# A first mixture's router taken in two halves, and sixteen scatters of the third moved past the end of its attention

### What does this kernel compute?

```python
x = x + tanh(g_ffn[1]) * L1_ffn(layernorm(x), router_w, w_gate, w_up, w_down, sh_gate, sh_up, sh_down, sh_gate_w)
x = x + tanh(g_ffn[2]) * L2_ffn(...)      # 2 of 16 experts, two shared ones (hidden width 256 together)
x = x + tanh(g_xattn[3]) * L3_xattn(...)  # 8 heads over the channels of each batch
x = x + tanh(g_ffn[3]) * L3_ffn(...)      # 4 of 16 experts, one shared (hidden width 128)
```

### Which lines change?

The first mixture's front stops after 8 batches (`ahead`). The other 8 are turned and routed one in each of the first 8 chunks of the shared expert, through `bank[6]` and a strip of `row_space`; the sums of the shared expert rotate over two banks in all three mixtures. The choice and placement of layer 1 are done in two groups of 8 batches: `choosing(0)` and `placing(0)` in chunks 0 to 9, `choosing(1)` and `placing(1)` from chunk 10, with an exponential of its own for each group on ACT. In all three mixtures DVE does the `shared_add`s ahead of `shared_hidden(n)` within a chunk. In the channel heads 32 instead of 48 scatters are issued, and the third mixture's POOL queue begins with the other 16. The diff, cut to its core:

```diff
@@ channel_heads
-            scatters = [(t, i) for t in range(LAST) for i in range(4)]
-            scatter_in = {13: 6, 14: 6, 15: 6, 16: 10, 17: 10, 18: 10}
+            scatter_in = {13: 6, 14: 6, 15: 6, 16: 6, 17: 4, 18: 4}
-                sent = iter(scatters)
+                sent = itertools.product(range(LAST), range(4))
@@ mixture
-            s_GU, s_XT, s_Y = bank[0:3], bank[7], bank[4:7]
-            count_at, pace = {1: (6, 2), 2: (2, 5), 3: (2, 4)}[layer]
+            s_GU, s_XT, s_Y = bank[0:3], bank[7], bank[4:6]
+            groups, starts, count_at, pace = {1: (((0, 8), (8, NB)), (0, 10), (5, 14), 2),
+                                              2: (((t0, NB),), (0,), (2,), 5), 3: (((t0, NB),), (0,), (2,), 4)}[layer]
+            ahead = NB // 2
+            late_xT = row_space[:, 7 * D:8 * D].rearrange("p (c q) -> p c q", c=C)
+            front_x = lambda b: xT[:, b % 2] if b < ahead else late_xT
+            front_T = lambda b: bank[4 + b % 2] if b < ahead else bank[6]
+            front_L = lambda b: bank[b % 2][:, 0:R] if b < ahead else bank[6][:, D:D + R]
@@ pool
-                pool.wait_ge(placed, 2)
-                for t in range(t0, NB):
+                for t in range(t0 - late // k, NB):
+                    if t in [g[0] for g in groups]:
+                        pool.wait_ge(placed, 2 * [g[0] for g in groups].index(t) + 2)
                     for i in range(k):
                         pool.indirect_dma_start(...)
@@ pe
                 def route_turn(b):
                     pe.wait_ge(normed, b + 1)
-                    if b >= 2:
+                    if b > ahead:
+                        pe.wait_ge(taken, b)
+                    elif 2 <= b < ahead:
                         pe.wait_ge(f_xT, b - 1)
...
-                    for b in range(-1, NB):
-                        if b + 1 < NB:
+                    for b in range(-1, ahead):
+                        if b + 1 < ahead:
                             route_turn(b + 1)
                         if b >= 0:
                             logits(b)
-                    pe.wait_ge(taken, NB)
+                    pe.wait_ge(taken, ahead)
...
-                        if i == 0 and t >= 3:
-                            pe.wait_ge(sh_added, t - 2)
+                        if i == 0 and t >= 2:
+                            pe.wait_ge(sh_added, t - 1)
...
                         if i == min(1, pieces - 1) and p + 1 < NB // 2:
                             turn_pair(p + 1)
+                    if not fronted and n < NB - ahead:
+                        route_turn(ahead + n)
+                    if n in count_at:
+                        count(count_at.index(n))
                     if n >= 2:
                         shared_down(n - 2)
+                    if not fronted and n < NB - ahead:
+                        logits(ahead + n)
@@ act
                 copy_pair(0)
                 if layer == 1:
+                    exps(0)
                 for n in range(len(chunks)):
                     gate(n)
                     p, i = chunks[n]
                     if i == min(1, pieces - 1) and p + 1 < NB // 2:
                         copy_pair(p + 1)
+                    if not fronted and n < NB - ahead:
+                        front_copy(ahead + n)
+                    if not fronted and n == starts[1] - 1:
+                        exps(1)
@@ dve
                 for n in range(len(chunks) + 3):
-                    if n < len(chunks):
-                        shared_hidden(n)
                     if n >= 3 and chunks[n - 3][1] == pieces - 1:
                         for u in range(2):
                             shared_add(2 * chunks[n - 3][0] + u)
+                    if not fronted and 1 <= n <= NB - ahead:
+                        take_logits(ahead + n - 1)
+                    if n < len(chunks):
+                        shared_hidden(n)
+                    if not fronted and n == NB - ahead:
+                        below_largest(1)
+                    g = sum(n >= start for start in starts) - 1
                     for _ in range(pace):
-                        next(first if n < count_at else second, None)
-                    for _ in first if n + 1 == count_at else ():
-                        pass
-                for _ in second:
+                        next(choice[g] if n < count_at[g] else placement[g], None)
+                    if n + 1 == count_at[g]:
+                        for _ in choice[g]:
+                            pass
+                    if n + 1 in starts:
+                        for _ in placement[g]:
+                            pass
+                for _ in placement[-1]:
                     pass
@@ third_mixture
-            mixture(3, rt, carve, LAST, scattered)
+            mixture(3, rt, carve, LAST, scattered, 16)
```

More of the change, by code:

```diff
@@ L1700, in make_before, with mixture @@
                                 pattern=[[1, P]], channel_multiplier=-1).then_inc(tri_ready, 1)
-    def mixture(layer, rt, carve, t0, scattered):
+    def mixture(layer, rt, carve, t0, scattered, late=0):
         m = MOE[layer]
@@ L1915, in shared_down, with count @@
                     last.then_inc(sh_used, 1)
+                def count(g):
+                    if layer < 3:
+                        pe.wait_ge(tri_ready, 2)
+                    pe.wait_ge(sel_ready, g + 1)
+                    if g:
+                        pe.wait_ge(placed, 2 * g)
+                    chosen = rt["sel"][:, slice(*groups[g])]
+                    nc.tensor.matmul(PRE[g].rearrange("p t e -> p (t e)"), rt["before"][:], flat(chosen), start=True,
+                                     stop=True)
+                    nc.tensor.matmul(CNT[g], ones[:], chosen.rearrange("p t e -> p e t"), start=True,
+                                     stop=True).then_inc(counted, 1)
                 turn_pair(0)
@@ L2061, in _, with take_logits @@
                     step(nc.vector.memset(best[:], FILL))
[L2062 to L2068 removed]
+                def take_logits(b):
+                    dve.wait_ge(l_ready, b + 1)
+                    nc.vector.tensor_copy(lg[:, b, :], front_L(b)).then_inc(taken, 1)
@@ L2069, in _ @@
+                for b in range(NB) if not fronted else ():
+                    nc.vector.tensor_scalar(xn[:, b, :], x[:, b, :], nmean[:, b:b + 1], rstd[:, b:b + 1], ALU.add,
+                                            ALU.mult).then_inc(normed, 1)
+                    if 2 <= b < ahead + 2:
+                        take_logits(b - 2)
                 if not fronted:
                     dve.wait_ge(normed, NB)
[L2071 to L2076 removed]
```

108 lines of the change are left out of this document (50 added, 58 removed).

### What did one profiled run look like?

One profiled execution on the slowest core, in us unless ns is written; L12 is line 12 of the kernel. 1 busy time (PEld: TensorE's weight loads), 2 busy tenths in 40 slices (PEclk: granted clock), 3 DMA queues, 4 the chain that ended last, 5 costly groups with the idle time before them and its releaser, 6 DMA issues. The chain is left out here.

```text
span 1382.2 us, 25401 instructions
## 1 busy us (share of the span) xinstructions
PE 1119.8 (81%) x7220; PEld 812.5 (59%) x7221; DVE 773.1 (56%) x2743; ACT 501.8 (36%) x1333; POOL 564.0 (41%) x852
## 2 busy tenths in 40 slices
PE   5467999999999946999967799858987865799960
PEld 4355877777777733666645576524554533588850
DVE  5758373124444435877537454474777743755546
ACT  0245311123333312666631144312765532144430
POOL 4561037603333335655405344420221556455540
PEclk9998699999999977999977999955999976899985
DMA  9689943213333353110001244351000112356647
GB/s 407 166 276 282 340 152 110 102 45 106 106 108 108 108 230 131 48 62 17 2 0 71 87 129 135 107 214 71 2 2 2 48 64 80 98 160 163 163 146 254
DMA packets 92377, 169.37 MB, mean 123 GB/s; under 512 B 11287, under 2 KB 70825, under 8 KB 91305
## 3 DMA queue, kind: packets, MB, share of 16 engines
q1 hardware_dynamic: 72585, 107.63, 25.6%
q0 software_dynamic: 17664, 48.91, 9.8%
q10 hardware_dynamic: 2043, 11.75, 2.1%
HBM read 82.64 MB, written 85.61 MB: 122 GB/s over the span
## 5 line engine op out<-in xcount | busy, mean ns | idle before, releaser
L1957 PE MATMUL bank<-weights,xT 128*128 x832 | 239.8, 411 | 0.5 <-ACT xT L2036 0.4
L1811 POOL DMA_INDIRECT slots_out<-weights,y_rows x128 | 122.6, 958 | 137.6 <-DVE y_rows L2175 93.5
L1805 POOL DMA_INDIRECT slots_in<-xn_wide,row_in x112 | 110.1, 983 | 117.1 <-DVE xn_wide L1638 83.9
L1957 PEld LDWEIGHTS bank<-weights,xT 128*128 128x128 f32 x832 | 141.9, 190 | 24.8 <-issue 1.2
L1811 POOL DMA_INDIRECT slots_out<-pack,y_rows x80 | 76.5, 957 | 149.8 <-DVE y_rows L2175 142.4
L2036 ACT COPY xT<-bank 128x256 f32<-128x256 f32 x208 | 77.4, 372 | 115.8 <-PE bank L1949 115.6
L1318 PE MATMUL bank<-ctx,weights 32*128 32x256 f32 x512 | 84.9, 453 | 39.5 <-DVE weights L1422 25.2
L1422 DVE TENSOR_REDUCE weights<-bank 128x2 f32<-128x512 f32 x128 | 85.7, 684 | 28.7 <-PE bank L1318 28.0
L1908 PE MATMUL bank<-weights,rows 128*128 128x256 f32 x256 | 75.5, 410 | 29.7 <-DVE x L2134 29.7
L1372 ACT ACTIVATE weights<-bank 128x512 f32<-128x512 f32 x128 | 72.6, 596 | 66.5 <-PE bank L1326 66.5
L2152 DVE TENSOR_TENSOR weights<-weights,bank 128x128 f32<-128x128 f32 x128 | 36.8, 288 | 104.6 <-ACT weights L2040 104.6
(11 more groups left out here) (408 smaller groups left out, 2518.2 us busy)
## 6 DMA issues: line engine op xcount, KB each, us to landing
slots_in<-xs_wide SPq DMA_DIRECT2D x16, 2112.0 KB, 18.9
weights<-slots_in SPq DMA_DIRECT2D x96, 132.0 KB, 2.3
xs_wide<-slots_in SPq DMA_DIRECT2D x72, 132.0 KB, 2.2
rows<-slots_out SPq DMA_DIRECT2D x16, 512.0 KB, 3.4
xn_wide<-slots_out SPq DMA_DIRECT2D x16, 512.0 KB, 4.9
weights<-in_l_gu SPq DMA_DIRECT2D x1, 7040.0 KB
pack<-slots_in SPq DMA_DIRECT2D x40, 132.0 KB
weights<-in_l_gu ACTq DMA_DIRECT2D x1, 4608.0 KB, 14.3
```

The lines of the kernel that those rows point to most:

```text
L1805: pool.indirect_dma_start(out=slots_in, in_=xn_wide[:, t, :], in_offset=None, out_offset=bass.IndirectOffsetOnAxis(ap=row_in[:, t, i:i + 1 ...
L1811: pool.indirect_dma_start(out=slots_out, in_=y[:, n % U, :], in_offset=None, out_offset=bass.IndirectOffsetOnAxis(ap=y_rows[:, n % U:n % U ...
L1957: last = nc.tensor.matmul(out, xT[:, n.c % 2, c, :], flat(gu_w[:, ds(e, 1), c, :]), start=(c == 0), stop=(c == C - 1 and layer != 2))
```

### How long did it take before?

| what | value |
|---|---|
| time, median of 3 runs | 1382.97 us (1382.49 to 1383.73) |
| the profiled execution | 1384.09 us |
| its span on the core | 1382.2 us |
| mean granted clock of PE | 0.898 |
| PE busy | 1119.8 us (81%) |
| DVE busy | 773.1 us (56%) |

### What did the forecast say?

The prediction took PE as layer 1's limit, PE's waits for additions as layer 2's target, and POOL as the limit ending the channel heads. Layers gave -7.0, -5.4 and -12.1, -24.5 us in all: 1358.5 us, range 1351 to 1371.

### Faster or slower?

Faster: a run takes 1.5% less time than it did.

The changed kernel takes 1362.2 us (median of four runs, 1360.3 to 1368.0), the kernel before 1383.4 us beside it: ratio 0.985, 95% interval 0.982 to 0.988. On a second chip the ratio was 0.983 (0.981 to 0.985, median 1360.5). The forecast was 1358.5 us in a range of 1351 to 1371. The measured time lies 3.7 us above the forecast and within its range; the stages under it were not all what the sum said.

What follows compares the result with a forecast made beforehand.

Steps and rivals of the forecast that it cites:

- The same work beside the shared expert: Layer 1: eight batches' transposes and logits, moved into the shared expert, are not hidden and cost 0.70 us each, +5.6 us.
- handovers: Layer 1: in chunks 0, 1 and 7 PE waits for ACT's copy before the logits, +1.0 us (0 to 2).
- clock: Layer 1: the low-clock stretch in the shared expert lasts 2.8 us longer than 7.9, half lost, +1.4 us.
- The waits for `shared_add`: Layer 1: additions placed first run under `gate_up`, freeing 6.6 us of PE's waits, less one late pair: net -5.6 us.
- Layer 2, -5.4: Layer 2's shared expert: four waits of 1.57 us go, -6.3; two banks cost +0.5 once and +0.4 at the end.
- Layer 3, -12.5 +0.4: Channel heads: ten fewer scatters between roots 13 and 15 save 12.5 us; a late last landing costs 0.4 us.
- A: Layer 1: the clock stays at 1.2 GHz while the late front runs, +21 us, 1379.5 us; chance 0.08.
- B: Layers 1 and 2: the additions don't come off the path, gains of 5.6 and 5.4 lost, 1369.5 us; chance 0.12.
- C: Layer 3: scatters bound it, so it gains 8 us instead of 12.1, 1362.6 us; chance 0.14.
- D: More than the sum: clock rises early, DVE stays ahead, no late pair or handover, -4.9 us, 1353.6 us; chance 0.12.
- E: Slower: two banks cost at all 21 pair boundaries; at 1.5 us each 18 us slower, 1401 us; chance 0.02.
- F: No effect: additions stay on the path and POOL's order did not hold batch 15, 1381.6 us; chance 0.02.

Runs made afterwards that it cites:

- front_whole: The changed kernel with the first mixture's front whole for all 16 batches and one group: 1362.7 us, ratio 0.9851 to the kernel before.
- scatters_alone: The kernel before with only the channel heads' scatters moved, 16 of them after the last root: 1376.0 us, ratio 0.9946.
- after_again: The changed kernel itself, unaltered, run again on a second chip: 1360.5 us, ratio 0.9832 to the kernel before.
- adds_first_alone: The kernel before with only DVE's order changed, a finished pair's additions ahead of the next product: 1370.9 us, ratio 0.9900.
- hidden_first: The changed kernel with DVE's old order, the next product ahead of the additions, on two output banks: 1395.8 us, ratio 1.0079.
- three_banks_23: The changed kernel with three output banks for the shared experts of layers 2 and 3, two in layer 1: 1358.9 us, ratio 0.9813.

### Why was the prediction right, point by point?

*The front shortened, -9.4.* Measured 9.38 (19.73 to 10.35 us). Right.

*The same work beside the shared expert +5.6, handovers +1.0, clock +1.4.* Together 8.0 us more; front_whole and after differ by 8.15 in the shared stage. The parts: 0.57 us a batch and not 0.70, so 4.6; handovers 1.2 instead of 1.0, and 0.3 more wait ahead of the first `gate_up`. The clock rose 6.6 us after `turn_pair(0)` in one profile and 11.4 in the other, around the 10.7 that I took. What I compared it with, 7.9, was the longest of its kind: in the five profiles with a whole front it rose 4.7 to 8.0 us after `turn_pair(0)`, 5.7 in the mean, and in the eight with a late front and the new order 6.6 to 11.5, 10.0 in the mean. Half of the 4.3 between them is 2.1 us where I had 1.4. The sum of the four, -1.4, is too small for the timed runs to see; against front_whole the two profiles of the changed kernel give -1.2 and +1.0.

*The waits for `shared_add`, -5.6.* The wait fell from 6.6 to 1.7 us, with two late pairs and not one, so that 4.9 came off. Five waits fewer also spare five restarts of 0.26 us, 1.3, which the term did not have: together 6.2. The mechanism was right and this term slightly undersized.

*The exponential in the middle, 0.* ACT's two table loads and the exponentials stand from 184.03 to 187.04, and PE has no wait behind them; its two waits for the additions in this stage begin near 213 and 229. Right.

*Layer 2, -5.4.* The stage was 7.3 us shorter, but only in part by the change. Its table of stretches before, after, and in scatters_alone, which does not touch it:

```profile
712.58:790.93 78.35, 58.22 (x229) 45.59 (x229) 46.80 (x167) 13.65 (x26) 31.65 (x34) 0.85 0.20 70
703.88:774.91 71.03, 54.81 (x229) 43.67 (x229) 46.72 (x167) 13.61 (x26) 31.54 (x34) 0.88 0.21 71
711.45:788.29 76.84, 55.13 (x228) 43.35 (x228) 46.78 (x167) 13.59 (x26) 31.75 (x34) 0.89 0.21 71
```

The waits for the additions fell by 3.7 us (13.6 to 9.9, where I had said near 8), and PE's busy time for the same products by 3.4, at a granted clock of 0.88 in place of 0.85; scatters_alone had that lower busy time without the change. The fair comparisons are those at an equal clock. Against scatters_alone the changed kernel's stage is 5.8 us shorter, and its waits are too (15.7 to 9.9). The second profile of the changed kernel, after_again, had PE busy for 58.8 us at 0.84, close to the kernel before: 73.22, 5.1 shorter, with waits of 7.9. So the term was right in mechanism and size, and the 1.9 us beyond it in the table were the clock's luck. "+0.5 once, +0.4 at the end" for the two banks: against adds_first_alone the stage is 1.5 us longer, 71.02 against 69.54. Near enough.

*Layer 3, -12.5 +0.4.* The heads gave 12.1. POOL was the last one at root 15 only, by 0.5 us and not 2, because DVE's variance came 5.34 us after root 14 and not 3.97; at root 14 DVE already was the last (0.49). The roots came 8.99 and 5.98 us after the ones before them. The 7.4 that I named as a sign for the first does not follow from my own sum: root 14 at 1133.3 is 8.6 us after root 13 at 1124.75. The shared stage lost 1.2 instead of 0.4. The loads did follow the last scatter's landing (1172.52 + 3.0), 1.4 us later than the list would have let them go, but PE was held longer still by the additions at low clock.

*What failed:* the premise that the routed stages keep their time. Of the ten profiles without extra products that have any part of the change, nine had at least one of the two stages longer than in the kernel before; in the profiled execution after, both were, by 5.0 us together. This took back what layers 1 and 2 gave beyond the sum (2.3 and 1.9 us), so that the span came out 2.4 us short of it. That the two nearly cancel is luck: the excess was mostly the clock, which rose earlier in layer 1 and was low for less of layer 2, and in after_again it is not there (layer 1 -7.1, layer 2 -5.1).

*The rivals.* A: no; the clock rose at the end of the first chunk in one profile and of the second in the other, with the late front's products between the large ones. B: no; the waits went in layer 1 for the most part, in layer 2 in part, and the stages were shorter by what was forecast or more, but for 0.3 us in after_again. C: its mechanism is there (the landing releases SP) and costs at most 1.4. D's early rise came in one profile of two, without the rest. E: this is what hidden_first shows, 1395.8 us; it needs the old order. F: no.

Why the routed stages start cold was settled in part. With extra products in the waits all six routed stages of three kernels kept their full speed; without them, six of 22 did. So the clock falls because of PE's waits ahead of the stage. Which of them tip it stays open: layer 2, untouched in scatters_alone, came out either way. Nor is a stage at full speed a sign that the clock had not fallen: ahead of layer 3's tiles it was at 0.50 in the kernel before and in three_banks_23 too, and rose 1.1 and 0.4 us before the first tile.

### What carries over to other kernels?

Before splitting a stage in two groups, look for the wait in it and try the order of the two operations on the engine that is waited for: one moved line was two thirds of this gain, while the large edit put nearly as much time into the stage (8.2 us) as it took out ahead of it (9.4). Work moved off a queue's critical path is safe to price by its rows, but a stage begun after a run of waits can start at the low clock, and that price stands in the next stage. Before a stage's gain is put down to an edit, compare PE's busy time for the same products: where it changed as well, a part of the gain is the clock's, and a second profile of the same kernel shows how large that part can be. Extra products can hold the clock, if all of them together are shorter than the wait; their price is to be read from the rows of such a product, both records of it.

### What did the runs show of the hardware?

- Two profiles of one kernel differ by 5 us of span (1360.2, 1365.2), with equal instructions; the granted clock rose after 154 us in one and after 159 in the other, and the low stretch around that handover was 20.5 and 27.3 us.
- A wait of PE costs more than its length: 0.26 us more at each `shared_down` of layer 1 (2.02 us with a wait of 0.89, 0.87 without one).
- Waits can cost twice: in hidden_first 9.2 us more of waits in layer 2 came with four stretches of 3.4 us at 0.50.
- One extra product of 256 columns is recorded as two passes, 0.22 us apart at a clock of 1.00 (20 products in 8.80 us).
